# Reordering the first batch of a selective-scan block, and halving 9 units a batch instead of 12

### What does this kernel compute?

```python
# x: (8, 112, 512) f32; D_INNER 1024, N 16, DT_RANK 128, 4 taps
def _L0_attn_ref(hidden_states, W_in, b_in, conv_w, conv_b, W_x, W_dt, b_dt, W_out, b_out, a_log, d_param):
    ...
    proj = hidden_states @ W_in + b_in
    hidden, gate = jnp.split(proj, 2, axis=-1)
    conv_out = jax.nn.silu(_causal_depthwise_conv(hidden, conv_w, conv_b))
    xproj = conv_out @ W_x
    dt_in, Bm, Cm = jnp.split(xproj, [DT_RANK, DT_RANK + N_], axis=-1)
    delta = jax.nn.softplus(dt_in @ W_dt + b_dt)
    A = -jnp.exp(a_log)
    y = _selective_scan(conv_out, delta, Bm, Cm, A)     # h = exp(dt*A)*h + dt*x*B ; y = sum_n h*C
    y = y + conv_out * d_param
    y = y * jax.nn.silu(gate)
    return y @ W_out + b_out
x = x + _L0_attn_ref(_layernorm(x, axis=-1), ...)
x = x + _L0_xattn_ref(_layernorm(x, axis=-1), ...)      # cross attention, not touched
x = x + _L0_ffn_ref(_layernorm(x, axis=-1), ...)        # ternary-weight FFN, not touched
```

### What does the change do?

In the prologue, the gate projection of batch 0 moves on PE behind the step projection and the turning of rows, into the banks `yb`; DVE adds its bias inside `period(0)`, and ACT applies Silu there. The convolution's activation of batch 0 is done in two halves of 448 columns, and the `W_x` products follow half by half. The rows of batches 1 to 7 are loaded ahead of `a_log`, `W_x`, `W_dt` and the gate's weights; their statistics end on ACT ahead of the taps' activations. The step bias and the seven copies into `hT` move from ACT to DVE, with `u` as their PSUM room. `sums_open` moves into `period(0)`. In every batch, units 1, 5 and 8 are no longer halved.

```diff
-    halved=(0, 1, 2, 3, 4, 5, 6, 7, 8, 11, 13, 15),
+    halved=(0, 2, 3, 4, 6, 7, 11, 13, 15),
...
+first_rows = y[1][0:L, :, :].rearrange("p c t -> p (c t)")[:, 0:DM]
 bout = y[0][0:L, :, :].rearrange("p c t -> p (c t)")[:, 0:DM]
...
 cleared = sem("cleared")
+conv_first, raw_gates = sem("conv_first"), sem("raw_gates")
 sums_open = sem("sums_open")
...
         sp.dma_start(vrow[BIN:BIN + 2, :], b_in.rearrange("(a n) -> a n", a=2)).then_inc(v_loaded, 16)
-        for half, loaded in ((0, w_hid_loaded), (1, w_gate_loaded)):
-            for k in range(KD):
-                cols = slice(half * DI, (half + 1) * DI)
-                sp.dma_start(w_in[:, k, cols], W_in[k * P:(k + 1) * P, cols]).then_inc(loaded, 16)
+        for k in range(KD):
+            sp.dma_start(w_in[:, k, 0:DI], W_in[k * P:(k + 1) * P, 0:DI]).then_inc(w_hid_loaded, 16)
+        sp.dma_start(rows[:, 1:B, :], x[1:B].rearrange("b t d -> t b d")).then_inc(rest_in, 16)
         sp.dma_start(a_neg[:, :, :], a_log.rearrange("(c p) n -> p c n", p=P)).then_inc(alog_loaded, 16)
...
         sp.dma_start(w_dt[:, :], W_dt).then_inc(w_x_loaded, 16)
-        sp.dma_start(rows[:, 1:B, :], x[1:B].rearrange("b t d -> t b d")).then_inc(rest_in, 16)
+        for k in range(KD):
+            sp.dma_start(w_in[:, k, DI:2 * DI], W_in[k * P:(k + 1) * P, DI:2 * DI]).then_inc(w_gate_loaded, 16)
         sp.dma_start(w_out[:, :, :], W_out.rearrange("(c p) n -> p c n", p=P)).then_inc(w_out_loaded, 16)
...
             act.wait_ge(hT_psum, b + 1)
-            nc.scalar.copy(hT[:, :, b, :], quad((pre0, pre1)[b % 2], None)).then_inc(hT_ready, 1)
+            nc.scalar.copy(hT[:, :, b, :], quad(pre0, None)).then_inc(hT_ready, 1)
...
+        def keep_mixed_half(b, half):
...
+            act.wait_ge(mix_psum, 2 * b + half + 1)
+            for c in range(4):
+                ct = 4 * half + c
+                i = nc.scalar.activation(z[:, ct, :], (pre1, pre0)[half][:, c * L:(c + 1) * L],
+                                         ACT.Identity, bias=vec[:, ct, CB:CB + 1])
+            i.then_inc(mix_ready, 1)
...
         def keep_mixed(b):
...
             for half in range(2):
-                act.wait_ge(mix_psum, 2 * b + half + 1)
-                for c in range(4):
-                    ct = 4 * half + c
-                    i = nc.scalar.activation(z[:, ct, :], (pre1, pre0)[half][:, c * L:(c + 1) * L],
-                                             ACT.Identity, bias=vec[:, ct, CB:CB + 1])
-                i.then_inc(mix_ready, 1)
+                keep_mixed_half(b, half)
...
-        def keep_xp(b):
+        def first_gates():
...
+            for half in range(2):
+                act.wait_ge(raw_gates, half + 1)
+                both = gate[0][:, 4 * half:4 * half + 4, :]
+                nc.scalar.activation(both, both, ACT.Silu).then_inc(gate_ready, 1)
...
+        def keep_xp(b, of_dt=pre1[:, 0:L], of_bc=pre1[0:2 * N, P:P + L]):
             act.wait_ge(xp_psum, b + 1)
             due(act, z_psum, 2 * b)
-            nc.scalar.copy(dtin[:, :], pre1[:, 0:L]).then_inc(xp_ready, 1)
+            nc.scalar.copy(dtin[:, :], of_dt).then_inc(xp_ready, 1)
             due(act, bc_stored, 16 * b)
-            nc.scalar.copy(bcT[:, :], pre1[0:2 * N, P:P + L]).then_inc(xp_ready, 1)
+            nc.scalar.copy(bcT[:, :], of_bc).then_inc(xp_ready, 1)
...
+            if isinstance(b, int) and b == 0 and g == 0:
+                act.wait_ge(sums_open, 1)
             due(act, y_ready, GROUPS * b + g - 1)
...
                     if s == at["silu"]:
+                        if isinstance(b, int) and b == 0:
+                            first_gates()
                         silus(b + 1, 1 - p)
...
         keep_hidden(0)
+        rstd_of(1, B - 1, 2)
         act.wait_ge(bias_done, 5)
-        keep_mixed(0)
-        silus(0, 0)
-        keep_xp(0)
-        keep_z(0)
-        rstd_of(1, B - 1, 2)
+        for half in range(2):
+            keep_mixed_half(0, half)
+            act.wait_ge(mix_ready, half + 1)
+            nc.scalar.activation(conv[0][:, 4 * half:4 * half + 4, :], z[:, 4 * half:4 * half + 4, :],
+                                 ACT.Silu).then_inc((conv_first, conv_ready)[half], 1)
+        keep_xp(0, yb[0][:, 0:L], yb[1][0:2 * N, 0:L])
         exp_of(0, 0)
         ln_of(0, 0)
-        for b in range(1, B):
-            keep_hT(b)
-        act.wait_ge(sums_open, 1)
         run(act, period)
...
         def turn_h(b):
-            dst = (pre0, pre1)[b % 2]
+            dst = pre0 if b == 0 else u[:, b % RU, :]
+            src = first_rows if b == 0 else rows[:, b, :]
             pe.wait_ge(hn_ready, b + 1)
...
             for k in range(KD):
-                i = nc.tensor.transpose(dst[:, k * L:(k + 1) * L], rows[:, b, k * P:(k + 1) * P],
+                i = nc.tensor.transpose(dst[:, k * L:(k + 1) * L], src[:, k * P:(k + 1) * P],
                                         ident[0:L, 0:L])
...
+        def open_sums():
...
+            pe.wait_ge(raw_gates, 2)
+            for i in range(2):
+                m = nc.tensor.matmul(yb[i][:, 0:NC * L], ident[:, :], w_in[:, 0, 0:NC * L], start=True, stop=True)
+            m.then_inc(sums_open, 1)
...
         def project_dt(b):
-            pe.wait_ge(gate_ready, 2 * b + 2)
+            if isinstance(b, int) and b == 0:
+                pe.wait_ge(mix_ready, 2)
+            else:
+                pe.wait_ge(gate_ready, 2 * b + 2)
             pe.wait_ge(xp_ready, 2 * b + 1)
...
                             project_gate(b + 1, half)
+                    if s == at["mix"][1] and isinstance(b, int) and b == 0:
+                        open_sums()
                     if s == at["xp"]:
...
         mix_taps(0, 1)
-        pe.wait_ge(w_gate_loaded, 16 * KD)
-        project_gate(0, 0)
-        project_gate(0, 1)
         pe.wait_ge(w_x_loaded, 32)
-        project_x(0, 0)
+        for half in range(2):
+            pe.wait_ge((conv_first, conv_ready)[half], 1)
+            for i, (first, m) in enumerate(((0, R), (R, 2 * N))):
+                for c in range(4 * half, 4 * half + 4):
+                    done = nc.tensor.matmul(yb[i][0:m, 0:L], w_x[:, c, first:first + m], conv[0][:, c, :],
+                                            start=(c == 0), stop=(c == CT - 1))
+        done.then_inc(xp_psum, 1)
         project_dt(0)
-        pe.wait_ge(z_ready, 2)
         for b in range(1, B):
             turn_h(b)
-        for i in range(2):
-            m = nc.tensor.matmul(yb[i][:, 0:NC * L], ident[:, :], w_in[:, 0, 0:NC * L], start=True, stop=True)
-        m.then_inc(sums_open, 1)
+        pe.wait_ge(w_gate_loaded, 16 * KD)
+        project(yb[0], CT, 0).then_inc(gate_psum, 1)
+        project(yb[1], CT + 4, 0).then_inc(gate_psum, 1)
         pe.wait_ge(hT_ready, B)
...
             for b in range(first, first + n):
-                dve.wait_ge(moved_ready, b + 1)
-                nc.vector.tensor_scalar(rows[:, b, :], rows[:, b, :], mv[:, b, 0:1], rstd[:, b:b + 1],
+                if b > 0:
+                    dve.wait_ge(moved_ready, b + 1)
+                nc.vector.tensor_scalar(first_rows if b == 0 else rows[:, b, :], rows[:, b, :], mv[:, b, 0:1], rstd[:, b:b + 1],
                                         ALU.subtract, ALU.mult).then_inc(hn_ready, 1)
...
                                     of_states(bc[p], 0, k), ALU.mult).then_inc(u_done, 1)
...
+        def first_gates():
...
+            for half in range(2):
+                dve.wait_ge(gate_psum, half + 1)
+                nc.vector.tensor_tensor(gate[0][:, 4 * half:4 * half + 4, :], quad(yb[half], None),
+                                        vec[:, 4 * half:4 * half + 4, BIN + 1:BIN + 2].broadcast_to([P, 4, L]),
+                                        ALU.add).then_inc(raw_gates, 1)
...
                     scan(*unit)
+                if isinstance(b, int) and b == 0 and s == SCAN_LAG:
+                    first_gates()
                 unit = unit_at(b, p, s, C_LAG, late, this)
...
         normalise(1, B - 1, 2)
+        dve.wait_ge(conv_ready, 1)
+        for half in range(2):
+            dve.wait_ge(z_psum, half + 1)
+            nc.vector.tensor_tensor(z[:, 4 * half:4 * half + 4, :], quad((pre0, pre1)[half], None),
+                                    vec[:, 4 * half:4 * half + 4, BDT:BDT + 1].broadcast_to([P, 4, L]), ALU.add)\
+                .then_inc(z_ready, 1)
...
+        def keep_hT(b):
+            dve.wait_ge(hT_psum, b + 1)
+            nc.vector.tensor_copy(hT[:, :, b, :], quad(u[:, b % RU, :], None)).then_inc(hT_ready, 1)
...
+        for b in range(1, 5):
+            keep_hT(b)
         softplus_sum(0)
         softplus_lost(0, 0)
+        for b in range(5, B):
+            keep_hT(b)
         run(dve, period)
```

### What does the profiler show before the change?

How to read it: one execution, slowest core, us unless ns; L and a number is a source line. 1 busy time by engine, 2 the same in 40 slices (tenths; PEclk the granted TensorE clock), 3 DMA queues, 4 the chain that set the end, 5 groups by cost and what they waited for, 6 DMA issues and landing times. The chain is left out here.

```text
span 839.4 us, 13736 instructions
## 1 busy us (share of the span) xinstructions
PE 719.4 (86%) x4716; PEld 599.2 (71%) x4716; DVE 623.8 (74%) x683; ACT 602.4 (72%) x1611; POOL 378.7 (45%) x234
## 2 busy tenths in 40 slices
PE   5959599898997998989986678796999999986996
PEld 5949489597795996976964446684898888764553
DVE  4248799999999999999999997313344454366983
ACT  2388999999999999999999772455333332158782
POOL 0406769789789798797896983000000000000000
PEclk9969989999999999999998568998999999998998
DMA  8540200201102002002025200791110000000101
GB/s 289 173 165 2 89 1 2 100 13 44 68 0 88 22 0 89 22 12 99 0 89 182 89 1 22 230 316 73 48 49 30 19 36 38 1 1 0 34 23 33
DMA packets 18500, 54.31 MB, mean 65 GB/s; under 512 B 2449, under 2 KB 3473, under 8 KB 16914
## 3 DMA queue, kind: packets, MB, share of 16 engines
q1 hardware_dynamic: 18450, 53.72, 19.1%
HBM read 48.32 MB, written 5.39 MB: 64 GB/s over the span
## 5 line engine op out<-in xcount | busy, mean ns | idle before, releaser
L1013 POOL TENSOR_TENSOR h<-h,bc 128x896 f32<-128x896 f32 x126 | 263.5, 2091 | 105.1 <-DVE h L1417 64.9
L1131 ACT ACTIVATE dA<-dt,a_neg 128x111 f32<-128x111 f32 x1024 | 293.6, 377 | 11.6 <-DVE h L1417 11.1
L1417 DVE TENSOR_TENSOR_SCAN h<-dA,u 128x896 f32<-128x896 f32 x128 | 257.0, 2008 | 7.0 <-ACT dA L1131 7.0
L1256 PE MATMUL yb<-h,ident 128*128 128x224 f32 x640 | 156.4, 389 | 37.9 <-POOL h L1017 17.2
L1256 PEld LDWEIGHTS yb<-h,ident 128*128 128x128 f32 x640 | 125.9, 208 | 61.1 <-POOL h L1017 20.7
L1408 DVE TENSOR_TENSOR u<-u,bc 128x896 f32<-128x896 f32 x128 | 140.4, 1098 | 8.3 <-PE pre L1193 3.4
L1200 PE MATMUL pre<-hT,w_in 128*128 (+1 forms) x1024 | 121.0, 279 | 1.5 <-ACT z L1064 1.1
L1200 PEld LDWEIGHTS pre<-hT,w_in 128*128 128x128 f32 x1024 | 120.8, 196 | 1.8 <-ACT z L1064 1.3
L1017 POOL TENSOR_TENSOR h<-h 128x448 f32<-128x448 f32 x94 | 106.5, 1133 | 7.4
L1267 PE MATMUL pre<-w_out,ym 128*112 128x512 f32 x128 | 64.0, 646 | 5.2 <-ACT z L1095 5.2
L1217 PE MATMUL pre<-hid,diag 128*128 128x112 f32 x512 | 59.7, 275 | 2.5 <-ACT hid L1055 2.5
(11 more groups left out here) (169 smaller groups left out, 965.5 us busy)
## 6 DMA issues: line engine op xcount, KB each, us to landing
bc<-bc_dram SPq DMA_DIRECT2D x8, 1792.0 KB, 6.5
raw<-in_L_ffn_w_dram SPq DMA_DIRECT2D x2, 4096.0 KB, 28.6
w_in<-in_L_attn_W_in_dram SPq DMA_DIRECT2D x8, 512.0 KB, 7.9
hT<-in_ctx_dram SPq DMA_DIRECT2D x4, 750.0 KB
kv<-in_ctx_dram SPq DMA_DIRECT2D x4, 750.0 KB
w_out<-in_L_attn_W_out_dram SPq DMA_DIRECT2D x1, 2048.0 KB, 15.7
x_dram<-x SPq DMA_DIRECT2D x8, 224.0 KB, 2.3
xa<-x_dram SPq DMA_DIRECT2D x8, 224.0 KB, 7.8
```

The costliest lines, as they stand in the source:

```text
L1013: i = nc.gpsimd.tensor_tensor(states, states, of_states(bc[p], 1, k), ALU.mult)
L1131: i = nc.scalar.activation(dA[:, k % RA, (c * NU + n) * L + 1:(c * NU + n + 1) * L], dt[p][:, ct, 1:L], ACT.Exp, scale=a_neg[:, ct, state: ...
L1256: i = nc.tensor.matmul(yb[g % 2][:, 0:NC * L].rearrange("p (c t) -> p c t", c=NC), ident[:, :], h[:, k % RH, :, n, :], start=False, skip_g ...
L1417: nc.vector.tensor_tensor_scan(states, dA[:, k % RA, :], u[:, k % RU, 0:NC * NU * L], 0.0, ALU.mult, ALU.add).then_inc(scan_done, 1)
```

### How fast was the old version?

| | |
|---|---|
| time, median of 3 (lowest, highest) | 839.84 us (838.78, 841.5) |
| profiled execution: time, span | 841.2 us, 839.4 us |
| busy over the span: PE, PEld, DVE, ACT, POOL | 719.4, 599.2, 623.8, 602.4, 378.7 us |
| 0 to 20 us: PE, DVE, ACT, POOL busy | 9.86, 10.25, 4.75, 1.96 us |
| 20 to 40 us | 20.00, 5.43, 7.12, 8.63 us |
| 40 to 60 us (granted clock 0.66) | 9.69, 8.07, 14.79, 0.00 us |
| 60 to 85 us | 23.86, 18.98, 21.30, 15.55 us |
| 85 to 105 us | 9.93, 15.76, 19.88, 14.39 us |
| bulk of the other rows of `x` lands; rows of the other batches normalised | 28.8 us; 47.1 to 50.4 us |
| one ACT table load; Silu of 128x896; copy of 128x448 out of PSUM | 1.28; 0.95; 0.53 us |

### What did the forecast say?

It took DVE and ACT to bound the batches and PE the prologue. Batch 1's hidden projection 6.4 us sooner, 1 us repaid by ACT, batches zero: 839.8 - 5.4 = 834.4 us, range 829.5 to 838.5.

### Faster or slower?

The kernel now needs 1.4% less time.

Timed on one chip in turns, the changed kernel takes 828.37 us (median; 826.56 to 830.81) and the kernel before 840.67 us (838.78 to 841.86): 12.3 us less, ratio 0.9858, 95% interval 0.982 to 0.9895. The forecast was 834.4 us with a range from 829.5 to 838.5: right in direction, less than half of the size.

What follows compares the result with a forecast made beforehand.

Steps and rivals of the forecast that it cites:

- Amid the batches DVE and ACT bound the kernel ... little can be won in the batches themselves: Batches: DVE and ACT each busy over 52 of 53 us, PE 48.15, so the saving must come from the prologue.
- POOL loses three adds a batch but bounds nothing. I count both as zero: Batches: POOL's three fewer adds and PE's added matmuls were each counted as 0 us.
- TensorE's extra matmuls: Batches: unhalving adds 6 matmuls a batch, at most 2.3 us against 4.85 us idle in 53; counted as zero.
- The prologue's path: Prologue: the kernel waits for PE; a saving before batch 1's hidden projection comes off the end nearly whole.
- batch 1's hidden projection: Prologue on PE: starts about 6.4 us sooner, near 53.3 us instead of 59.73.
- The products with W_x: Prologue on PE: done at about 35 us instead of 40.2, 5.2 us won.
- From there to the last turned row: Prologue after the W_x products: about 11 us with copies on DVE and statistics early, 8.5 us won.
- The gate projection: Prologue on PE: leaves the path to the W_x products but comes back before batch 1's hidden projection, costing 7.3 us.
- The Silu of the gates in batch 0: Period 0 on ACT: two Silu halves repay 1 us of the prologue's gain.
- the 5.4 us forecast: Whole kernel: the prologue's net gain at the end, after ACT repays 1 us in period 0.
- The rival named: Added matmuls 1 us late in each of 7 batches, gate projection 3 us slower: about 844 us; slower given 0.09.

### Why was the prediction wrong?

**The main cause.** The change saves time in two places, and the forecast saw one. With only units 1, 5 and 8 unhalved and the old prologue the kernel took 832.61 us against 840.54, 7.9 us less. With only the new prologue it took 835.22, 5.3 us less. (These are differences of medians; by the ratios of the runs it is 7.1 and 3.6 us.) The whole change gave 12.3 us (828.37 against 840.67). The larger part is that GpSimd no longer holds up VectorE: GpSimd's sums of the state pairs of units 1 and 5 ran just when VectorE issued the product of step and convolution of 128x224, and that of unit 8 when it issued the first softplus sum. VectorE then stood still until the sum's end, inside its own instruction: the products took 727 ns in the mean instead of 458, the softplus sum 1481 instead of 1093, and a batch about 56.5 us instead of 55.35.

**What proves it.** When GpSimd had an add of the same shape (128x448, from two constant tiles, used by nobody) in place of those sums, the products were back at 673 ns and a batch gained only 0.3 us in place of 1.1, although TensorE had the new mix of matmuls. When it had a fill of zeros there, which reads nothing, a product issued with 0.33 us of the fill left took 0.37 us, no longer than alone, a batch gained 1.05 us and the kernel took 831.82 us. The Trainium skill, SBUF — State Buffer, section "Who interferes with whom", says that a VectorE instruction with two SBUF inputs contends with a GpSimd instruction that reads SBUF, not with one that only writes it. The traces agree on both halves: behind unit 5 of the same batch the product took 0.97 us under a sum that reads and 0.37 us under a fill. The same section of the Trainium skill speaks of an exclusive lock that is held for the whole instruction. The traces agree with that too: in batches 0 to 6 of the kernel before all 21 held products end 0.25 to 0.26 us after GpSimd's sum, whether 0.40 us of the sum was left at their issue (0.66 us in all) or 1.10 us (1.36 us in all). VectorE's scan and its inputs `u`, which read one operand from PSUM, show no such hold: the scan takes 2.01 us whether GpSimd runs or not, `u` 1.10 us.

**The step that failed.** "Amid the batches DVE and ACT bound the kernel ... little can be won in the batches themselves", and "POOL loses three adds a batch but bounds nothing. I count both as zero". The busy time was taken for work. VectorE was busy for 52.37 of 53 us before and 52.09 of 53 after, and yet about 2% of a batch went, since 1.46 us a batch of that busy time was waiting for GpSimd's reads of SBUF to end. VectorE bounded the batches, as said, but GpSimd set how long its operations took. The sign was in the trace of the kernel before: one operation of one shape took 0.38 us in one place and 0.88 us in another.

**TensorE's extra matmuls cost nothing.** The forecast put them at zero, since six matmuls a batch of 389 ns fit into TensorE's idle time, and the zero held: in the same 53 us TensorE was busy for 49.88 us instead of 48.15, and over the whole run it stood idle for 28.9 us ahead of its summing matmuls instead of 37.9 us. The count behind it was wrong. A summing matmul of the program stands in the trace as two records (40 a batch by the kernel's loop, 80 in the trace), so the trace shows not 6 but 12 more a batch (736 against 640 in 8 batches), of 389 ns each: 4.7 us and not 2.3, nearly all of the 4.85 us that were idle. It did no harm because the records overlap: the group's busy time grew by 10.7 us in all, 1.3 us a batch.

**The prologue's path was read rightly, its gain at least 1.1 us too large.** The forecast had batch 1's hidden projection start 6.4 us sooner, at 53.3 us; it started at 54.45, 5.3 us sooner. The first projection of batch 0 itself began late, at 14.63 us instead of 12.07, when its weights landed; it was 13.99 us in the other run with the new order of loads, and 12.2 to 13.1 us in the three further runs with the old; no run took the order of loads alone. The taps behind it began 1.0 us later than in the kernel before (23.35 against 22.35). The products with W_x ended at 36.06 us and not at 35 as forecast. From there to the last turned row it was 10.3 us, 0.7 less than forecast. The gate projection took 8.42 us instead of 7.3 (9.38 us in the run with the prologue alone): TensorE had only short turns and gaps ahead of it, and its granted clock between 44 and 55 us was 0.84 in the mean (0.74 in the other run), a mixture of its two levels of 1.2 and 2.4 GHz, then 1.00 with 7.31 us for the next projection. The Trainium skill, TensorE: Matmul & The Clock Gate, section "Part 1: The HAM clock gate", says that a gate before the array sets its clock by how busy TensorE has been; this agrees. In the kernel before, the granted clock was 0.66 from 40 to 60 us, but only short turns ran there, 9.69 us in all. The Silu of the gates in batch 0 then took 1.04 us of ScalarE, as forecast (1 us). Where batch 1's scans start, the lead was 4.33 us with the whole change and 4.11 us with the prologue alone, beside the 5.4 us forecast. Chance has its part in these leads: with the old prologue batch 1's hidden projection starts at 59.73 us in the kernel before, and at 58.57, 59.15 and 57.73 us in three further runs, with the new one at 54.45 and 54.68. Mean against mean that is 4.2 us sooner, and not 5.3. The time of 835.22 us, 5.3 us less, has an interval from 1.4 to 5.9 us less and doesn't tell the two apart.

**The rival named**, a time of about 844 us because late TensorE slots and a gate projection 3 us slower at the lower clock eat the gain, did not come: the clock took 1.1 us here and 2.1 us with the prologue alone, and not 3, and the batches became shorter.

### What carries over to other kernels?

On an engine that is always busy, compare one shape's durations over its places before calling its time fixed: where the same operation takes 0.38 us here and 0.88 us there, the difference is a wait that no idle column shows. Lay GpSimd's timeline beside VectorE's, and look for VectorE operations with two SBUF inputs that are issued while GpSimd reads SBUF. Moving a little work from an engine that bounds nothing can then pay more than a shorter prologue: here three sums of 1.13 us a batch, taken from GpSimd and made up in TensorE's idle time, gave 7.9 us in all, the new prologue 5.3 us (7.1 and 3.6 us by the ratios).

### What did the runs show of the hardware that was not expected?

- A VectorE product of 128x224 with two SBUF inputs, issued under a GpSimd sum that reads SBUF, ended 0.25 to 0.26 us after that sum each time; alone it takes 0.38 us in all. The first softplus sum (128x896, 1.09 us alone) ended 0.95 us after it.
- Under a GpSimd fill (128x896 f32, 0.85 us) the same product took 0.37 to 0.38 us and was not held.
- The fill of 128x896 took 0.85 us where GpSimd's add of 128x448 took 1.13 us.
